# GpSimd's keys and features behind VectorE's SBUF operations, epsilon and causal openings as one block, experts' biases gated on VectorE

## The chip, the cores and the metric

One Trainium2 chip, all 8 cores, each with its own part of the batch (two of sixteen sequences of 64 tokens) and no exchange between cores. The metric is the time of one execution on the device in microseconds, which is that of the slowest core.

## The reference

Four layers on 16 x 64 tokens of width 128, 16 heads of width 8, all float32. `x` is the stream, `ctx` the second input:

```python
# layer 0: self attention (rotary, causal), cross attention on ctx (rotary), feed-forward
x = x + attn(ln(x), ln(x), causal=True) @ wo + bo
x = x + attn(ln(x), ctx) @ wo + bo
x = x + gelu_tanh(ln(x) @ fc1 + b1) @ fc2 + b2
# layer 1: cross attention on ln(ctx), feed-forward
x = x + attn(ln(x), ln(ctx)) @ Wo.T + bo
x = x + silu(x @ W1.T + b1) @ W2.T + b2
# layer 2: the 10 tokens of the highest score are replaced by cross attention's output
x = where(top10(x @ score_w), attn(x, ctx) @ out_w.T + out_b, x)
# layer 3: self attention, cross attention on ln(ctx), 8 experts with the best 2 gated
x = x + attn(ln(x), ln(x)); x = x + attn(ln(x), ln(ctx))
h = ln(x); gates = softmax(top2(h @ router.T + rb))
x = x + sum_e gates[e] * (gelu(h @ fc1[e].T + b1[e]) @ fc2[e].T + b2[e])
```

## The kernel before

Each core holds its 128 tokens as a 128 x 128 tile with the width on the partitions (`stream`, in SBUF), and walks through six attentions (sa0, ca0, ca1, ca2, sa3, ca3), two feed-forwards (ff0, ff1) and the experts. The program is written by hand, one list of instructions for each engine (the blocks `sp`, `pool`, `act`, `dve`, `pe`), and the order in a list is the order of the work; semaphores join the lists. TensorE works in PSUM, ScalarE applies functions, VectorE moves and combines, GpSimd (POOL in rows) prepares SBUF tensors for later stages, and SP's queue loads all weights ahead, in one order.

A norm is made of matmuls: `centre` subtracts the mean (`ps_centred`), ScalarE squares (L418), and `mean_of` sums the squares into `ps_variance` in `close_variance` (L827), which was opened in `open_variance` (L819) with an epsilon from `eps_col`. ScalarE's logarithm and exponential (L412, L414) give `root`, and `features` on VectorE (L592, L594) makes `feat` from it: centred value times gain times root, then plus a bias. Where the centred value has been copied to `centred_sb` (ff0, sa3), both inputs of L592 lie in SBUF.

At the start TensorE multiplies zeros (`keep_warm`, L795) while inputs arrive and while it waits for ScalarE. `score` (L881) multiplies queries with keys for two sequences of two banks each; in sa0 the causal mask is first put into the banks by `mask_scores` (L866), which opens them. VectorE takes row maxima (L610) and subtracts them (L616); the second bank is shifted by ScalarE in four parts (L446), then TensorE transposes bank by bank (L971), ScalarE takes exponentials, and denominators and outputs are multiplied (L988). VectorE inverts the denominators (L634). Behind that the output joins the stream: `open_join` (L804) starts `ps_centred` with the old stream plus bias, which GpSimd has made in `add_bias` (L331), and `join_heads` (L811, L813) adds the heads. `between` puts preparations for the next stage into TensorE's list among the transposes.

GpSimd's list: `spread_keys` (L341) copies keys into four slots, `gain` (L322) scales weights, L366 and L368 make two sets of features of the context. In ca0, VectorE finishes the queries with a sum (L690) and a product with the root (L692), both from SBUF. In ff0, L703 copies the product `w2c` to SBUF ahead of the first product that reads it (L1079), and ScalarE's activations (L460) stand behind a table load (L405).

The experts: TensorE computes a chunk of the next expert's hidden layer (L1152) and a chunk of this expert's output (L1162) in turn, ScalarE applies gelu (L549), VectorE adds gate times output to a running mix (L782, L784). The gates are made once on VectorE (L771). The sum of gate times bias is made on TensorE: the gates are transposed (L1169), ScalarE copies them (L556), and a product with `moe_b2` (L1172) is added in `ps_stream` to the turned stream (L1146); VectorE adds that to the mix ahead of expert 6 (L778).

Of the kernel before, what the change touches and what calls it, by code (L numbers as in the profile page):

```python
# [17 lines left out]
P = 128  # L18
# [82 lines left out]
WARM = {"start": 12, "first square": 3, "first root": 3}  # L101
# [5 lines left out]
def build(nc, x_in, ctx_in, weights, w2t_in, mlp_w, moe_w1, moe_w2, moe_b2, router_w, cols, moe_cols, early, late, out):  # L107
    with ExitStack() as ctx:
# [11 lines left out]
        moe_b2_sb = sb("moe_b2_sb", [EXPERTS, D])  # L120
# [55 lines left out]
        gates_t = sb("gates_t", [EXPERTS, P])  # L176
# [52 lines left out]
        gates_turned, gates_copied, last_ready = sem("gates_turned"), sem("gates_copied"), sem("last_ready")  # L229
# [46 lines left out]
        def _(sp):  # L276
# [15 lines left out]
            sp.dma_start(moe_b2_sb[:, :], moe_b2).then_inc(moe, 16)  # L292
            sp.dma_start(moe1_sb[:, :, :], moe_w1).then_inc(moe, 16)
            sp.dma_start(moe2_sb[:, :, :, :], moe_w2).then_inc(moe, 16)
            sp.wait_ge(mixed, EXPERTS)
# [5 lines left out]
        def _(pool):  # L301
# [65 lines left out]
            add_bias("ca0", small("ca0", "bo"))  # L367
            pool.tensor_scalar(ctx3_feat[:, :], ctx_hat[:, :], col("ctx3", "g"), col("ctx3", "b"), ALU.mult, ALU.add).then_inc(ctx3_ready, 1)  # L368
            gain("ca1", "q")
            add_bias("ff0", col("ff0", "bo"))  # L370
            spread_keys("ca1")
# [27 lines left out]
        def _(act):  # L399
# [143 lines left out]
            for e in range(EXPERTS):  # L543
# [10 lines left out]
                if e == 3:  # L554
                    act.wait_ge(gates_turned, 1)
                    nc.scalar.copy(gates_t[:, :], ps_x[0:EXPERTS, P:2 * P]).then_inc(gates_copied, 1)  # L556
# [3 lines left out]
        def _(dve):  # L560
# [101 lines left out]
            v.memset(eps_col[:, :], LN_EPS).then_inc(sums_made, 1)  # L662

# [5 lines left out]
            v.memset(mean16[:, :], 1.0 / D)  # L669
            v.memset(huge16[:, :], 2.0 ** 113)  # L670
# [104 lines left out]
            for e in range(EXPERTS):  # L775
                if e == EXPERTS - 2:
                    dve.wait_ge(last_ready, 1)
                    link(v.tensor_tensor(mix[:, 0, :], ps_stream, last, ALU.add))  # L778
                    last = mix[:, 0, :]
# [3 lines left out]
                else:  # L783
                    v.scalar_tensor_tensor(mix[:, e + 1, :], ps_e[e % 2][:, 0:D], gates[:, e:e + 1], last, ALU.mult, ALU.add).then_inc(mixed, 1)  # L784
                dve.wait_ge(mixed, e + 1)
# [4 lines left out]
        def _(pe):  # L790
# [72 lines left out]
            def mask_scores(s):  # L863
                later = causal16[:, :].rearrange("p (o k) -> p o k", o=1).broadcast_to([P, SLOTS, SEQ])
                for b in range(s * STRIPS, (s + 1) * STRIPS):
                    mm(ps_s[:, b, 0:SLOTS * SEQ], ident16[:, :], later, start=True, stop=False)  # L866

            def score(name):
                a = ATTNS.index(name)
                opened = name not in ("ca2", "sa3")  # L870
                for s in range(SEQS_CORE):
                    if s == 1 and name == "sa0":
                        mask_scores(1)
# [86 lines left out]
            def attention(name):  # L960
# [36 lines left out]
                if has_norm(name):  # L997
                    open_join(name)
# [293 lines left out]
```

## Time and profile before

| what | value |
|---|---|
| timed runs | 88.29 us, the median of 3 (88.19 to 88.39) |
| profiled execution | 88.94 us, span of its slowest core (core 1) 87.0 us |
| spans of the 8 cores | 85.7 to 87.0 us |
| busy of core 1 | TensorE 79.8 us (92%), weight loads 62.5, ScalarE 47.7, VectorE 43.5, GpSimd 20.9 |
| the chain of waits by engine | TensorE 68%, VectorE 18%, ScalarE 6%, GpSimd 2% |
| DMA | 8.03 MB, the engines busy in the first 13 or 14 of 40 slices of 2.2 us, about 320 GB/s there |

The span reaches from a core's first instruction to its last; the rest of an execution's time lies around it. A busy TensorE isn't one at its peak, since matmuls overlap. Where an engine waits, the row of the instruction behind it names in brackets how long and for whom. The granted clock is a share of full speed (2.4 GHz).

### The profile page before, as it was taken

To read this page: it belongs to the slowest core of one execution; us is meant where nothing else is said; L and a number is where in the kernel's file an instruction comes from. 1 tells how busy PE (TensorE), PEld (TensorE's weight loads), DVE (VectorE), ACT (ScalarE), POOL (GpSimd) and SP (SyncE) were. 2 spreads that over 40 slices of the span, in tenths; PEclk is the share of its full clock that TensorE was granted. 3 is DMA by queue.
4 is the path that set the end of the run, shared out by engine and by line. 5 is a ranking of instruction groups with operands and counts; after the bars stand their busy time and mean duration, and the time that the engine had idled before them with its cause. 6 is when DMAs were issued, how large, how long until landed. Compare 5 with 4: busy or idle time off the path is not lost.

```text
span 87.0 us, 2468 instructions; the slowest of 8 cores (85.7 to 87.0 us)
## 1 busy us (share of the span) xinstructions
PE 79.8 (92%) x1001; PEld 62.5 (72%) x1001; DVE 43.5 (50%) x143; ACT 47.7 (55%) x144; POOL 20.9 (24%) x42
## 2 busy tenths in 40 slices
PE   5999899989987999989999889999999899999980
PEld 4659578756676976659667657765478799998970
DVE  2005697557665245670496569852961373111220
ACT  0524647623828761896865144612634988874650
POOL 3550632991007019007045620002000000000000
PEclk9999999999999999999999999999999999988899
DMA  1799899999999200000000000000000000000001
GB/s 26 152 234 288 223 308 362 269 316 354 316 320 331 117 8 0 0 8 0 0 0 0 8 0 0 0 0 8 0 8 0 0 0 0 0 0 8 0 0 30
DMA packets 2906, 8.03 MB, mean 92 GB/s; under 512 B 712, under 2 KB 1616, under 8 KB 2640
## 3 DMA queue, kind: packets, MB, share of 16 engines
q1 hardware_dynamic: 2464, 7.57, 27.8%
q10 hardware_dynamic: 432, 0.32, 1.8%
q8 instruction: 8, 0.13, 0.6%
q14 instruction: 2, 0.02, 0.1%
HBM read 7.82 MB, written 0.07 MB: 91 GB/s over the span
## 4 chain that ended last, share of the span: by engine, by line
PE 68%; DVE 18%; ACT 6%; issue 3%; POOL 2%; DVEq 0%; POOLq 0%
PE ps_s L1152 9%; PE ps_s L971 7%; PE ps_s L988 5%; PE ps_k L1162 5%; PE ps_s L795 5%; PE ps_q L1162 4%; DVE row_max L610 4%; PE ps_s L881 4%; PE ps_k L827 3%; DVE rden L634 3%; PE ps_x L813 2%; ACT shifted L446 2%; PE ps_k L819 2%; PE ps_x L804 2%; ACT root L414 2%
## 5 line engine op out<-in xcount | busy, mean ns | idle before, releaser
L549 ACT ACTIVATE hid_e<-ps_s,moe_cols_sb 128x128 f32<-128x128 f32 x32 | 11.4, 368 | 3.6 <-PE ps_s L1152 2.0
L1152 PE MATMUL ps_s<-feat,moe_sb 128*128 128x128 f32 x64 | 12.5, 286 | 0.3 <-DVE feat L594 0.3
L446 ACT ACTIVATE shifted<-ps_s,row_max 128x64 f32<-128x64 f32 x24 | 5.6, 315 | 9.5 <-DVE row_max L610 9.5
L610 DVE TENSOR_REDUCE row_max<-ps_s 128x4 f32<-128x256 f32 x24 | 9.0, 416 | 3.2 <-PE ps_s L881 3.2
L1152 PEld LDWEIGHTS ps_s<-feat,moe_sb 128*128 128x128 f32 x64 | 9.9, 201 | 0.6 <-DVE feat L594 0.6
L971 PE MATMUL ps_s<-ident,shifted 128*128 128x128 f32 x48 | 9.3, 297 | 0.5 <-ACT shifted L446 0.2
L454 ACT ACTIVATE probs_t<-ps_s 128x256 f32<-128x256 f32 x24 | 8.7, 386 | 1.8 <-PE ps_s L971 1.8
L405 ACT ACT_TABLE_LOAD x6 | 7.7, 1283 | 2.2 <-issue 2.1
L634 DVE RECIPROCAL rden<-ps_s 128x64 f32<-128x64 f32 x12 | 6.6, 558 | 3.6 <-PE ps_s L988 3.6
L881 PE MATMUL ps_s<-keys,queries 32*64 32x256 f32 x96 | 6.9, 386 | 1.1 <-ACT queries L527 0.4
L971 PEld LDWEIGHTS ps_s<-ident,shifted 128*128 128x128 f32 x48 | 5.0, 144 | 3.0 <-ACT shifted L446 1.1
L616 DVE TENSOR_TENSOR shifted<-ps_s,row_max 128x256 f32<-128x256 f32 x18 | 7.0, 415 | 0.0
L795 PE MATMUL ps_s<-zeros 128*32 128x256 bf16 x31 | 5.9, 344 | 0.9 <-POOL zeros L310 0.9
L418 ACT ACTIVATE squares<-ps_x 128x128 f32<-128x128 f32 x6 | 1.7, 278 | 9.1 <-PE ps_x L813 7.5
L1162 PE MATMUL ps_q<-moe_sb,hid_e 128*128 128x128 f32 x32 | 6.5, 288 | 0.0
L1162 PE MATMUL ps_k<-moe_sb,hid_e 128*128 128x128 f32 x32 | 6.1, 288 | 0.0
L881 PEld LDWEIGHTS ps_s<-keys,queries 32*64 32x64 f32 x96 | 3.2, 130 | 3.6 <-DVE queries L692 0.7
L331 POOL TENSOR_SCALAR stream_next<-stream,cols_sb 128x128 f32<-128x128 f32 x3 | 1.8, 605 | 15.5 <-DVE stream L574 15.5
L574 DVE TENSOR_TENSOR stream<-ps_u,stream_next 128x128 f32<-128x128 f32 x8 | 2.3, 289 | 6.0 <-PE ps_u L1103 2.3
L988 PE MATMUL ps_s<-probs_t,late_sb 128*32 128x64 f32 x192 | 5.1, 224 | 0.0
L1162 PEld LDWEIGHTS ps_q<-moe_sb,hid_e 128*128 128x128 f32 x32 | 5.1, 202 | 0.0
L1162 PEld LDWEIGHTS ps_k<-moe_sb,hid_e 128*128 128x128 f32 x32 | 4.9, 199 | 0.2
(227 smaller groups left out, 154.3 us busy)
## 6 DMA issues: line engine op xcount, KB each, us to landing
moe_sb<-in_moe_w SPq DMA_DIRECT2D x2, 2048.0 KB
w_sb<-in_weights SPq DMA_DIRECT2D x4, 320.0 KB, 9.7
mlp_sb<-in_mlp_w SPq DMA_DIRECT2D x2, 512.0 KB, 9.3
w2t_sb<-in_w2t SPq DMA_DIRECT2D x1, 256.0 KB, 6.4
w_sb<-in_weights SPq DMA_DIRECT2D x1, 256.0 KB, 9.0
w_sb<-in_weights SPq DMA_DIRECT2D x1, 192.0 KB, 5.0
late_sb<-in_late ACTq DMA_DIRECT2D x1, 152.0 KB, 4.5
w_sb<-in_weights ACTq DMA_DIRECT2D x1, 128.0 KB, 2.5
```

The lines of the kernel that those rows point to most:

```text
L405: nc.scalar.preload_act_table_set(name)
L446: ins = nc.scalar.activation(shifted[:, ACT_BANK, keys_t], ps_s[:, ACT_BANK, keys_t], ACT.Identity, bias=row_max[:, ACT_BANK, t:t + 1])
L454: nc.scalar.activation(probs_t[:, b], both, ACT.Exp, scale=SCALE).then_inc(probs_ready, 1)
L549: nc.scalar.activation(hid_e[:, e % 2, c, :], ps_s[:, c, 0:P], ACT.Gelu, bias=moe_cols_sb[:, i:i + 1]).then_inc(expert_active, 1)
L610: v.tensor_reduce(row_max[:, b], scores[b % STRIPS], AX_X, ALU.max, negate=(b == ACT_BANK)).then_inc(row_max_ready, 1)
L634: v.reciprocal(rden[:, s], ps_s[:, s * STRIPS, 0:SEQ]).then_inc(den_inverted, 1)
L795: mm(bank[0:BLOCK_F, WARM_N:2 * WARM_N], zeros16[:, :].broadcast_to([P, BLOCK_F]), zeros16[:, :].broadcast_to([P, WARM_N]), start=True, st ...
L881: ins = mm(ps_s[h * SEQ:(h + 1) * SEQ, s * STRIPS + g, 0:SLOTS * SEQ], queries[r, s], keys[r, a, s].rearrange("p t k -> p (t k)"), start=n ...
L971: ins = nc.tensor.transpose(ps_s[:, b, at:at + HALVES * SEQ], shifted[:, b, j * BLOCK:(j + 1) * BLOCK], ident[:, :])
L988: ins = mm(ps_s[k * BLOCK_F:(k + 1) * BLOCK_F, s * STRIPS + (what is not None), 0:SEQ], cells[:, h * HALF_F:h * HALF_F + BLOCK_F], probs_t ...
L1152: mm(ps_s[:, c, 0:P], moe1_sb[:, e, c * P:(c + 1) * P], feat[:, :], start=True, stop=True).then_inc(expert_hidden, 1)
L1162: ins = mm(ps_e[e % 2][:, 0:D], hid_e[:, e % 2, c, :], moe2_sb[:, e, c, :], start=(c == 0), stop=(c == CH - 1))
```

## The change

On GpSimd, the second set of context features waits for the queries of ca0, and the keys of ca1 wait for the features of ff0. On TensorE, the first centring comes ahead of the epsilon block, with one zero matmul less; the mask opens all four banks before the first scores; the join of sa0 is opened ahead of the values of ca0. On VectorE, two memsets come earlier; and the experts' biases, loaded as one table that is repeated on all partitions, are gated and added up by eight operations, two after each of four mixes, so that the transposed gates, their copy and the product go away.

```diff
-WARM = {"start": 12, "first square": 3, "first root": 3}
+WARM = {"start": 12, "first square": 2, "first root": 3}
...
-        moe_b2_sb = sb("moe_b2_sb", [EXPERTS, D])
+        moe_b2_sb = sb("moe_b2_sb", [P, EXPERTS, D])
...
-        gates_t = sb("gates_t", [EXPERTS, P])
+        gated_b = sb("gated_b", [P, EXPERTS, D])
...
             sp.dma_start(router_sb[:, :], router_w).then_inc(moe, 16)
-            sp.dma_start(moe_b2_sb[:, :], moe_b2).then_inc(moe, 16)
             sp.dma_start(moe1_sb[:, :, :], moe_w1).then_inc(moe, 16)
             sp.dma_start(moe2_sb[:, :, :, :], moe_w2).then_inc(moe, 16)
+            sp.dma_start(moe_b2_sb[:, :, :], moe_b2).then_inc(moe, 16)
...
             add_bias("ca0", small("ca0", "bo"))
+            pool.wait_ge(queries_ready, 2)
             pool.tensor_scalar(ctx3_feat[:, :], ctx_hat[:, :], col("ctx3", "g"), col("ctx3", "b"), ALU.mult, ALU.add).then_inc(ctx3_ready, 1)
             gain("ca1", "q")
             add_bias("ff0", col("ff0", "bo"))
+            pool.wait_ge(feat_ready, 2)
             spread_keys("ca1")
...
-                if e == 3:
-                    act.wait_ge(gates_turned, 1)
-                    nc.scalar.copy(gates_t[:, :], ps_x[0:EXPERTS, P:2 * P]).then_inc(gates_copied, 1)
...
             v.memset(eps_col[:, :], LN_EPS).then_inc(sums_made, 1)
+            v.memset(mean16[:, :], 1.0 / D)
+            v.memset(huge16[:, :], 2.0 ** 113)
...
             v.tensor_copy(ident16[:, :], ident[:, :])
-            v.memset(mean16[:, :], 1.0 / D)
-            v.memset(huge16[:, :], 2.0 ** 113)
...
                 if e == EXPERTS - 2:
-                    dve.wait_ge(last_ready, 1)
-                    link(v.tensor_tensor(mix[:, 0, :], ps_stream, last, ALU.add))
+                    dve.wait_ge(bias_gated, EXPERTS)
+                    link(v.tensor_tensor(mix[:, 0, :], gated_b[:, EXPERTS - 1, :], last, ALU.add))
...
+                if 1 <= e < 5:
+                    for i in (2 * e - 2, 2 * e - 1):
+                        if i == 0:
+                            dve.wait_ge(stream_turned, 1)
+                            so_far = ps_stream
+                        else:
+                            dve.wait_ge(bias_gated, i)
+                            so_far = gated_b[:, i - 1, :]
+                        v.scalar_tensor_tensor(gated_b[:, i, :], moe_b2_sb[:, i, :], gates[:, i:i + 1], so_far, ALU.mult, ALU.add).then_inc(bias_gated, 1)
...
-            def mask_scores(s):
+            def mask_scores():
-                for b in range(s * STRIPS, (s + 1) * STRIPS):
+                for b in range(BANKS):
                     mm(ps_s[:, b, 0:SLOTS * SEQ], ident16[:, :], later, start=True, stop=False)
...
-                    if s == 1 and name == "sa0":
-                        mask_scores(1)
...
                     mm(ps_u[:, 2 * P:3 * P], mean_of[:, :], ctx_squares[:, :], start=True, stop=True).then_inc(ctx_variance_ready, 1)
+                    pe.wait_ge(folds_act_copied, 1)
+                    open_join("sa0")
                     project_values("ca0", ctx_sb, ps_q[:, 3 * P:4 * P])
-                    pe.wait_ge(folds_act_copied, 1)
...
-                if has_norm(name):
+                if has_norm(name) and name != "sa0":
                     open_join(name)
...
             pe.wait_ge(sums_made, 1)
-            open_variance()
             pe.wait_ge(centre_made, 1)
             pe.wait_ge(x_loaded, 16)
             mm(ps_centred, centre[:, :], x_first[:, :], start=True, stop=True).then_inc(centred_ready, 1)
+            open_variance()
             keep_warm(WARM["first square"], ps_s[:, 3])
...
-            mm(ps_stream, stream[:, :], ident[:, :], start=True, stop=False)
+            mm(ps_stream, stream[:, :], ident[:, :], start=True, stop=True).then_inc(stream_turned, 1)
...
-                if e == 2:
-                    pe.wait_ge(gates_ready, 1)
-                    nc.tensor.transpose(ps_x[0:EXPERTS, P:2 * P], gates[:, :], ident[:, :]).then_inc(gates_turned, 1)
-                if e == 4:
-                    pe.wait_ge(gates_copied, 1)
-                    mm(ps_stream, gates_t[:, :], moe_b2_sb[:, :], start=False, stop=True).then_inc(last_ready, 1)
...
-        "moe_b2": a["L3_xattn_e_fc2_b"],
+        "moe_b2": np.broadcast_to(a["L3_xattn_e_fc2_b"][None], (P, EXPERTS, D)),
```

Where instructions move, TensorE's order at the scores of sa0 was this before (`causal` is the mask, `gained_sb` a weight for ca0, and the count at a row's end is that of equal rows in a run):

```order
L866 MATMUL ps_s<-causal,ident 128x256 x2
L881 MATMUL ps_s<-keys,queries 64x256 x4
L866 MATMUL ps_s<-causal,ident 128x256 x2
L881 MATMUL ps_s<-keys,queries 64x256 x4
L887 MATMUL ps_x<-gained_sb,centre 128x128
```

and is this now, with lines numbered some ten higher:

```order
L877 MATMUL ps_s<-causal,ident 128x256 x4
L890 MATMUL ps_s<-keys,queries 64x256 x8
L896 MATMUL ps_x<-gained_sb,centre 128x128
L909 MATMUL ps_x<-cols_sb,w_sb 128x1
L909 MATMUL ps_x<-cols_sb,turned_sb 128x1
```

All four masks now stand ahead of the eight score matmuls, which follow each other.

GpSimd's order from the context features of ca0 to the keys of ca1 was this before, with its waits (`ctx_feat` is both sets of context features, `keys` in the last row the keys of ca1):

```order
L366 TENSOR_SCALAR ctx_feat<-ctx_hat,cols_sb 128x128 [waits ctx_hat_ready]
L331 TENSOR_SCALAR stream_next<-stream,small_sb 128x128 [waits stream_copied]
L368 TENSOR_SCALAR ctx_feat<-ctx_hat,cols_sb 128x128
L322 TENSOR_SCALAR gained_sb<-w_sb,cols_sb 128x128 [waits w_loaded_ca1]
L331 TENSOR_SCALAR stream_next<-stream,cols_sb 128x128 [waits stream_copied]
L341 TENSOR_TENSOR keys<-keys_raw,early_sb 128x512 [waits keys_raw_ready]
```

and is this now:

```order
L366 TENSOR_SCALAR ctx_feat<-ctx_hat,cols_sb 128x128 [waits ctx_hat_ready]
L331 TENSOR_SCALAR stream_next<-stream,small_sb 128x128 [waits stream_copied]
L370 TENSOR_SCALAR ctx_feat<-ctx_hat,cols_sb 128x128 [waits queries_ready]
L322 TENSOR_SCALAR gained_sb<-w_sb,cols_sb 128x128 [waits w_loaded_ca1]
L331 TENSOR_SCALAR stream_next<-stream,cols_sb 128x128 [waits stream_copied]
L341 TENSOR_TENSOR keys<-keys_raw,early_sb 128x512 [waits keys_raw_ready,feat_ready]
```

No instruction changed its place in this list; two of them wait for one semaphore more.

On VectorE, the mixes of the experts followed each other directly; this is the order now from the first mix on (`gated_b` is the running sum of gated biases, `moe_b_sb` the bias table, `ps_u` in its first row the turned stream):

```order
L783 TENSOR_SCALAR mix<-ps_q,gates 128x128 [waits expert_out,gates_ready]
L785 SCALAR_TENSOR_TENSOR mix<-ps_k,gates,mix 128x128 [waits expert_out,mixed]
L795 SCALAR_TENSOR_TENSOR gated_b<-moe_b_sb,gates,ps_u 128x128 [waits stream_turned]
L795 SCALAR_TENSOR_TENSOR gated_b<-moe_b_sb,gates,gated_b 128x128 [waits bias_gated]
L785 SCALAR_TENSOR_TENSOR mix<-ps_q,gates,mix 128x128 [waits expert_out,mixed]
L795 SCALAR_TENSOR_TENSOR gated_b<-moe_b_sb,gates,gated_b 128x128 [waits bias_gated] x2
```

Two bias operations stand between a mix and the next, four times.

## Rows read from the trace of the kernel before

**Rows 1.** The list of cores: span in us, mean granted TensorE clock.

```profile
core 6: 86.3 us, clock 1.000
```

**Rows 2.** The chain of waits on core 6, its start: start us, length us, what.

```profile
3.62 0.73 PE ps_k L819 x2
4.34 0.43 PE ps_x L1016 x2
4.77 0.75 PE ps_s L795 x3
...
6.25 0.63 PE ps_s L795 x3
```

**Rows 3.** The same chain at the scores of sa0.

```profile
10.42 0.14 issue
10.56 0.66 PE ps_s L881 x8
11.22 0.32 PE ps_s L866 x2
...
13.29 0.28 PE ps_s L971 x2
```

**Rows 4.** The timeline of core 6 there: start, busy us, engine, what [idle <- releaser].

```profile
10.56 0.66 PE L881 MATMUL ps_s<-keys,queries 32*64 32x256 f32 x8 [0.32 <-DVE queries L601]
...
12.03 0.93 ACT L446 ACTIVATE shifted<-ps_s,row_max 128x64 f32<-128x64 f32 x4 [1.00 <-DVE row_max L610]
```

**Rows 5.** The timeline of core 6 at the queries of ca0.

```profile
18.50 0.61 POOL L331 TENSOR_SCALAR stream_next<-stream,small_sb 128x128 f32<-128x128 f32 x1
18.79 0.29 DVE L690 TENSOR_TENSOR rope_q<-rope_q 128x128 f32<-128x128 f32 x1
...
19.09 0.44 POOL L368 TENSOR_SCALAR ctx_feat<-ctx_hat,cols_sb 128x128 f32<-128x128 f32 x1
19.21 0.46 DVE L692 TENSOR_TENSOR queries<-rope_q,root 128x128 f32<-128x128 f32 x1
```

**Rows 6.** The timeline of core 6 at the features of ff0.

```profile
26.95 1.04 POOL L341 TENSOR_TENSOR keys<-keys_raw,early_sb 128x512 f32<-128x512 f32 x1
...
27.26 1.28 ACT L405 ACT_TABLE_LOAD   x1
...
27.34 0.80 DVE L592 SCALAR_TENSOR_TENSOR feat_a<-centred_sb,cols_sb,root 128x128 f32<-128x128 f32 x1 [0.86 <-ACT root L414]
...
28.37 0.68 DVE L703 COPY w2c_sb<-ps_q 128x512 f32<-128x512 f32 x1
...
29.04 1.14 ACT L460 ACTIVATE hid<-ps_s,cols_sb 128x128 f32<-128x128 f32 x4 [0.50 <-PE ps_s L1075]
```

**Rows 7.** Tile feat_a on core 1: ns min/median/max, first and last start.

```profile
L592 DVE SCALAR_TENSOR_TENSOR feat_a<-centred_sb,cols_sb,root x2: 347/570/794, 27.1 to 52.0; 128x128 f32<-128x128 f32 x2
```

**Rows 8.** The chain of waits on core 6 among the experts.

```profile
75.11 0.11 PE ps_x L1169
75.22 0.22 PE ps_k L1162 x2
...
78.79 0.41 PE ps_u L1172 x2
79.20 0.42 PE ps_k L1162 x2
```

**Rows 9.** The timeline of VectorE on core 6: a mix.

```profile
75.00 0.35 DVE L784 SCALAR_TENSOR_TENSOR mix<-ps_q,gates,mix 128x128 f32<-128x128 f32 x1 [1.44 <-PE ps_q L1162]
```

**Rows 10.** Windows of core 6: stretch, length, busy by engine, clock, DMA, GB/s.

```profile
72.00:74.00 2.00, 2.00 (x20) 2.00 (x20) 0.87 (x3) 1.68 (x6) 0.00 (x0) 1.00 0.00 0
```

**Rows 11.** Windows of core 1, the same columns.

```profile
77.00:82.50 5.50, 5.50 (x41) 5.21 (x40) 1.01 (x4) 3.29 (x10) 0.00 (x0) 0.82 0.01 3
```

**Rows 12.** The timeline of core 6 at the end of sa0.

```profile
14.87 1.16 DVE L634 RECIPROCAL rden<-ps_s 128x64 f32<-128x64 f32 x2 [0.22 <-PE ps_s L988]
...
15.28 1.04 POOL L341 TENSOR_TENSOR keys<-rope_k,early_sb 128x512 f32<-128x512 f32 x1
```

More of the change, by code:

```diff
@@ L228, in build @@
         logits_ready, middle_ready, tanh_ready, gates_ready = sem("logits_ready"), sem("middle_ready"), sem("tanh_ready"), sem("gates_ready")
-        gates_turned, gates_copied, last_ready = sem("gates_turned"), sem("gates_copied"), sem("last_ready")
+        stream_turned, bias_gated = sem("stream_turned"), sem("bias_gated")
         expert_hidden, expert_active, expert_out, mixed = sem("expert_hidden"), sem("expert_active"), sem("expert_out"), sem("mixed")
@@ L1042, in _ @@
             pe.wait_ge(mask_made, 1)
-            mask_scores(0)
+            mask_scores()
             pe.wait_ge(keys_act_spread, 1)
```

## The prediction

> **What bounds the kernel now.** I read the list of cores first, then the chain of waits, then the timeline around each place that the diff touches. The list of cores picks the execution to count in: the profiled run took 88.94 us, 1.94 us more than the 87.0 us span of its slowest core, core 1. That core lost clock late (granted clock 0.82 for 5.5 us [rows 11]), which costs 5.5 x 0.18 = 1.0 us. Core 6 kept 1.00 throughout and spans 86.3 us [rows 1]; 86.3 + 1.94 = 88.24 us, which is the median of the timed runs (88.29 us) to 0.05. So the sum is made on core 6, and set against 88.29 us.
>
> In the chain the reader is to see a single thread that hops between engines in the attention stages and stays on TensorE in the expert stage. What counts is whether an instruction that goes away stands in that thread. Five places do or may.
>
> **A, the start.** TensorE works through these rows without a pause. Of its two levels (1.2 and 2.4 GHz) the three zero matmuls at 4.77 us show the lower one, 0.25 us each; the next three, from 6.25 us, take 0.63 together, so the rise falls among them [rows 2] (the granted clock reads 1.00 all along; this is read from durations). The first f32 pair after the zeros takes 0.73, the second 0.43, whichever it is; putting the centring ahead of the epsilon block therefore removes no work, but lets ScalarE square 0.4 us earlier beside it. The engine itself then remains the limit up to the variance, and it has one zero matmul less: 0.25 us at the low level. As the engine is busy from the same moment in both kernels, I expect the rise at the same moment, and the saving is then at the high level: two matmuls of 256 columns take 0.32 there [rows 3], so 0.16 each. I take 0.15; ends 0.25 and, should one more matmul fall before the rise, 0.25 - 0.16 = 0.09 lost.
>
> **B, the causal openings.** Two of the four mask matmuls stood between the scores of the two sequences, 0.32 us in the chain [rows 3]. They move ahead of the first scores, where TensorE idles 0.32 us waiting for the queries [rows 4]: they just fit. Behind the scores the saving meets another limit: the second bank's transposes wait for ScalarE's four shifts, which end at 12.03 + 0.93 = 12.96 us [rows 4], while the transposes start at 13.29 [rows 3]. That leaves 0.33 less the hand-over; the one hand-over to TensorE in these rows is 0.14 [rows 3]. So B lies between 0.19 and 0.32; I take 0.27, nearer the row that is really removed. The early centring opening before the values of ca0 only swaps neighbours: the same four groups of matmuls run before the join, and the join was behind them, not behind the heads. Nothing, and the same if that cover went, since a matmul group is neither added nor dropped.
>
> **C, keys behind the features.** The features of ff0 took 0.80 us on VectorE [rows 6], against 0.35 for the same form (centred copy and root, both in SBUF) in sa3 [rows 7]. GpSimd's keys ran from 26.95 to 27.99 us, and the features ended 0.15 after them, at 28.14 [rows 6]. With GpSimd waiting until the features are done, 0.45 us goes. Is there room? ScalarE's first activation sat idle 0.50 us before it [rows 6], its table load being done at 28.54, so up to 0.50 can pass. The keys are next wanted by the scores of ca1, behind the whole feed-forward; GpSimd's following instruction waits for the stream of ff0 in any case. C = 0.45, ends 0 (see the first rival) and 0.50.
>
> **D, a context feature behind the queries.** The same pattern in ca0: queries of two SBUF tensors took 0.46 us, ending 0.14 after GpSimd's feature (19.09 + 0.44 = 19.53), while a sum of the same shape took 0.29 just before [rows 5]. D = 0.17. What now waits on GpSimd, that feature and one gain, is used only behind ff0; ends 0 and 0.17. That sum (18.79 us) ran unharmed although GpSimd was adding a bias (18.50 to 19.11) [rows 5]; so that addition, which stays where it is, is not expected to hold the queries. The Trainium skill (SBUF — State Buffer, Who interferes with whom) says that a VectorE instruction with two SBUF inputs fully blocks behind a GpSimd instruction that reads SBUF; by that rule the sum would have ended near 19.26, and D would be 0.10 and the total 0.07 less. The row disagrees, and I go by the row.
>
> **E, the biases.** The expert stage is TensorE's: 2.00 of 2.00 us busy, ScalarE 1.68 [rows 10]. Three pieces leave its chain: the transpose of the gates, 0.11; the bias product, 0.41; and the matmul behind it, which takes 0.42 instead of 0.22 [rows 8]. Together 0.11 + 0.41 + 0.20 = 0.72 us at full clock; ScalarE's copy of the gates goes too, beside that. In return VectorE gets eight operations, two after each of the mixes 1 to 4. One mix takes 0.35, and 1.44 us of idle time stands before it [rows 9]; two of 0.35 fit. The later addition keeps its place and only reads SBUF. Without that cover a mix would be late, and TensorE waits for the mix of two experts earlier, so another expert's eight pairs, 8 x 0.22 = 1.8 us [rows 8], lie between. The bias table grows from 4 to 512 KB and goes to the end of SP's queue: at the 320 GB/s of the table above some 1.6 us more behind transfers that end near 30 us, for a wait just ahead of the experts (rows 8 are their middle, at 75 us). Nothing. E = 0.72, which is also its upper end, since no more leaves; the lower end is the transpose alone, 0.11.
>
> The sum: 0.15 + 0.27 + 0.45 + 0.17 + 0.72 = 1.76 us; 88.29 - 1.76 = 86.53, so 86.5 us. The five stand one after another in the same thread, so they add. Of the profiled execution, were it to lose the same clock, it would make 88.94 - 1.76 = 87.2.
>
> **The rivals.** *VectorE's next copy takes the stall.* The keys now run beside the copy of w2c, 0.68 us [rows 6]. If GpSimd held it as it held the features, the keys would end at 28.03 + 1.04 = 29.07; the copy would end 0.15 later or, held from its start, 0.68 later, 29.75. The first product that reads it is due when the first activation is done, at 29.04 - 0.45 + 0.29 = 28.9 [rows 6], so it would come 0.3 to 0.85 late: C turns to between +0.15 and -0.4, 86.8 to 87.4 us. Against it: the two reciprocals, which read PSUM as that copy does, took their 0.58 each (1.16) although the second lay under another block of GpSimd keys (from 15.28, 1.04 us) [rows 12]. Chance 0.08.
>
> *VectorE becomes the limit among the experts.* If a bias operation took 0.80, as the features did, a pair would need 1.6 of 1.44 us, and four pairs would run 0.64 late: 87.2 us. Against it: GpSimd has nothing to do there. Chance 0.04.
>
> *Slower: the clock falls among the experts.* Core 1 ran 77.0 to 82.5 us at 0.82, between its two levels, in the middle of the unbroken expert matmuls [rows 11]. The change makes that stage denser still. If the timed runs, which by the sum on core 6 have none of it, lost clock over the whole stage, 64 pairs of 0.22 or 14 us [rows 8], it would cost 14 x 0.18 = 2.5 us: 89.0 us. It decides from 1.76 / 0.18 = 9.8 us on. For it: one die did it here. Against it: it ended by itself, other cores with the same work kept 1.00 [rows 10], and the stage becomes shorter. Chance 0.05. The Trainium skill (TensorE: Matmul & The Clock Gate, Part 1: The HAM clock gate) describes a limit on peak current that takes a whole die to 13/16 under dense matmuls and holds it while the load lasts; by that rule this rival would be the rule, and the trace agrees on the level (0.82) and the die, not on the holding.
>
> That the waits don't do what they say can be left out: in the order of GpSimd they stand right at the two instructions that overlapped.
>
> **How the numbers follow.** The forecast, with all five terms within their ends, has 0.79; the rivals 0.08, 0.04 and 0.05; a start whose clock rises late, or several terms at their low ends at once, the remaining 0.04. Low end: A 0.25, B 0.32, C 0.50, D 0.17, E 0.72 make 1.96 and 86.33, less 0.1 for the spread of the timed runs (88.19 to 88.39); high end: most of the first rival's reach, and the second's 87.2. So 86.2 to 87.2. Faster by over 0.2% (about what this kernel's measurement can tell from no change, 0.18 us) 0.93, within it 0.02, slower 0.05.
>
> **What would show it.** In the changed profile: the variance matmul of sa0 0.2 us or more earlier against the start; sixteen score matmuls in one run of about 1.2 us and no mask among them; features of ff0 at 0.35 and queries of ca0 at 0.29; the w2c copy still 0.68; no matmul into ps_u among the experts, all pairs 0.22 on a core at clock 1.00, and VectorE's pairs done before the next mix. Wrong would be: the same 0.80 elsewhere on VectorE, TensorE idle before an expert's product for want of a mix, or a last stage at a clock below 1 on both dies.

## The result and the profile after

The change took 86.88 to 88.61 us in four runs (88.4, 86.88, 88.61, 86.97; median 87.69) against 88.34 us before. In the first and third a single core ends about 2 us behind the median core (a lagging core); the ratio is of the two others, called undisturbed below: 0.9842, 95% interval 0.9816 to 0.9867, so 86.9 us for 88.3. The forecast was 86.5, range 86.2 to 87.2. The lagging core is a matter of its own, which the experiments take up first.

The profiled run is one with a lagging core, 88.4 us. The list of cores shows which:

```profile
core 3: 86.4 us, clock 1.000
...
core 6: 84.4 us, clock 0.997
```

Core 3 alone stands out (the medians of the dies are 84.6 and 84.5); core 6, on which the sum was made, is 1.9 us shorter than in the kernel before [rows 1] (its 0.997 falls behind its last matmul). The chain of waits on core 6 (start us, length us, what):

```profile
4.77 0.54 PE ps_s L806 x2
5.31 0.46 PE ps_k L838 x2
5.77 0.43 PE ps_s L806 x3
...
9.40 0.46 PE ps_s L877 x4
9.95 0.66 PE ps_s L890 x8
10.64 0.77 DVE row_max L611 x2
11.43 0.94 ACT shifted L450 x4
12.41 0.44 PE ps_s L982 x2
...
67.11 1.16 PE ps_s L1163 x8
```

These answer to [rows 2, 3]. Two zero matmuls stand where three did, and the masks (L877) lie ahead of the scores (L890) in one block; behind the scores the chain now leaves TensorE, for VectorE's maxima and ScalarE's shifts, and comes back to a pair of transposes of 0.44. The same chain on core 3:

```profile
5.31 0.73 PE ps_k L838 x2
6.04 0.75 PE ps_s L806 x3
...
9.65 0.43 PE ps_k L1043 x2
...
10.40 0.22 PE ps_q L1046 x2
...
11.54 0.46 PE ps_s L877 x4
12.00 0.66 PE ps_s L890 x8
```

It is the same work, with the three zeros behind the variance at 0.75 instead of 0.43: TensorE stayed at its lower level, where a pair of f32 matmuls takes 0.43, until the first one at 0.22 shows the higher level at 10.4 us. On core 6 the zeros at 5.77 us are fast already. So the scores start 2.05 us later on core 3, and nothing behind makes that good.

The timeline of core 6 at the queries of ca0, at the features of ff0 and, on VectorE, among the experts (start, busy us, engine, what, idle before and its releaser):

```profile
18.08 0.29 DVE L691 TENSOR_TENSOR rope_q<-rope_q 128x128 f32<-128x128 f32 x1
...
18.50 0.29 DVE L693 TENSOR_TENSOR queries<-rope_q,root 128x128 f32<-128x128 f32 x1
...
18.89 0.44 POOL L370 TENSOR_SCALAR ctx_feat<-ctx_hat,cols_sb 128x128 f32<-128x128 f32 x1 [0.51 <-DVE queries L693]
...
26.45 0.35 DVE L593 SCALAR_TENSOR_TENSOR feat_a<-centred_sb,cols_sb,root 128x128 f32<-128x128 f32 x1 [0.86 <-ACT root L418]
26.91 0.29 DVE L595 TENSOR_SCALAR feat<-feat_a,cols_sb 128x128 f32<-128x128 f32 x1
27.11 0.68 DVE L704 COPY w2c_sb<-ps_q 128x512 f32<-128x512 f32 x1
...
27.25 1.16 PE L1086 MATMUL ps_s<-feat,mlp_sb 128*128 128x128 f32 x8 [0.21 <-DVE feat L595]
27.28 1.04 POOL L341 TENSOR_TENSOR keys<-keys_raw,early_sb 128x512 f32<-128x512 f32 x1 [1.19 <-DVE feat L595]
...
73.73 0.35 DVE L785 SCALAR_TENSOR_TENSOR mix<-ps_q,gates,mix 128x128 f32<-128x128 f32 x1 [0.78 <-PE ps_q L1173]
74.00 0.73 DVE L795 SCALAR_TENSOR_TENSOR gated_b<-moe_b_sb,gates,gated_b 128x128 f32<-128x128 f32 x2
...
82.05 0.35 DVE L785 SCALAR_TENSOR_TENSOR mix<-ps_k,gates,mix 128x128 f32<-128x128 f32 x1 [0.82 <-PE ps_k L1173]
```

Against [rows 5, 6]: queries 0.29 instead of 0.46, features 0.35 instead of 0.80, GpSimd behind both, and the w2c copy 0.68 as ever under the keys. A pair of bias operations takes 0.73 among the experts, and the mix ahead of it still found 0.78 us of idle time where [rows 9] show 1.44. From the experts' first matmul to the end of the last mix: 67.11 to 82.40, 15.29 us. The chain of the kernel before on core 6 has 68.37 to 84.38 for it, 16.01 us:

```profile
68.37 1.16 PE ps_s L1152 x8
...
84.03 0.35 DVE mix L784
```

### The profile page after: what moved, and what is told of

It reads as the page before. It is cut to its first block, busy times and chain, and to the rows that moved or that the text cites. A ratio compares the mean times of both kernels' runs of the same rounds, so it can differ in the third digit from the quotient of the medians.

```text
span 86.4 us, 2468 instructions; the slowest of 8 cores (83.8 to 86.4 us)
## 1 busy us (share of the span) xinstructions
PE 80.0 (93%) x997; PEld 63.1 (73%) x997; DVE 45.3 (52%) x151; ACT 47.5 (55%) x143; POOL 20.9 (24%) x42
## 4 chain that ended last, share of the span: by engine, by line
PE 69%; DVE 16%; ACT 7%; issue 3%; POOL 2%; DVEq 0%; POOLq 0%
PE ps_s L1163 9%; PE ps_s L982 7%; DVE row_max L611 5%; PE ps_s L999 5%; PE ps_s L806 5%; PE ps_q L1173 4%; PE ps_k L1173 4%; PE ps_k L838 4%; PE ps_s L890 3%; ACT shifted L450 3%; DVE rden L635 3%; PE ps_x L824 2%; ACT root L418 2%; PE ps_k L830 2%; PE ps_x L815 2%
## 5 line engine op out<-in xcount | busy, mean ns | idle before, releaser
L1163 PE MATMUL ps_s<-feat,moe_sb 128*128 128x128 f32 x64 | 12.0, 277 | 0.3 <-DVE feat L595 0.3
L890 PE MATMUL ps_s<-keys,queries 32*64 32x256 f32 x96 | 6.7, 384 | 0.7 <-ACT queries L531 0.4
L890 PEld LDWEIGHTS ps_s<-keys,queries 32*64 32x64 f32 x96 | 3.4, 131 | 2.9 <-ACT queries L531 0.7
L999 PE MATMUL ps_s<-probs_t,values 128*32 128x64 f32 x192 | 4.9, 220 | 0.0
L806 PEld LDWEIGHTS ps_s<-zeros 128*32 128x32 bf16 x30 | 3.1, 118 | 2.4 <-POOL zeros L310 0.9
```

The costliest lines, as they stand in the source:

```text
L806: mm(bank[0:BLOCK_F, WARM_N:2 * WARM_N], zeros16[:, :].broadcast_to([P, BLOCK_F]), zeros16[:, :].broadcast_to([P, WARM_N]), start=True, st ...
L890: ins = mm(ps_s[h * SEQ:(h + 1) * SEQ, s * STRIPS + g, 0:SLOTS * SEQ], queries[r, s], keys[r, a, s].rearrange("p t k -> p (t k)"), start=n ...
L999: ins = mm(ps_s[k * BLOCK_F:(k + 1) * BLOCK_F, s * STRIPS + (what is not None), 0:SEQ], cells[:, h * HALF_F:h * HALF_F + BLOCK_F], probs_t ...
L1163: mm(ps_s[:, c, 0:P], moe1_sb[:, e, c * P:(c + 1) * P], feat[:, :], start=True, stop=True).then_inc(expert_hidden, 1)
```

## The experiments

**Which part of the start brings the lagging core?** The change removes a zero matmul and swaps two steps. Counted as lagging are runs in which a core stands 1.6 us or more above the run's median core.

The change with three zero matmuls behind the epsilon block, and with one:

```diff
-WARM = {"start": 12, "first square": 2, "first root": 3}
+WARM = {"start": 12, "first square": 3, "first root": 3}
```

```diff
-WARM = {"start": 12, "first square": 2, "first root": 3}
+WARM = {"start": 12, "first square": 1, "first root": 3}
```

> The changed kernel with three zero matmuls again ahead of the first variance (centring still ahead of epsilon). In the profile of the change one core kept TensorE at its lower level until 10.1 us while seven rose between 4.0 and 6.8, and that core alone made 86.4 us against 84.5; two of its four runs have such a core. Theory 1 (the missing zero matmul lets a core miss the rise): no run has a core more than 1.2 us behind the median core, all runs 86.9 to 87.2 (one more zero matmul, +0.15). Theory 2 (the new order of centring and epsilon does it): about half of the runs still have one, at 88.4 to 88.7. Theory 3 (chance, as likely in the kernel before, which had none in four runs): lagging cores in a few runs of both kernels.

> The changed kernel with only one zero matmul ahead of the first variance. Theory 1 (fewer zeros, more missed rises): most of the runs have a lagging core, 88.2 to 88.6; runs without one 86.7 to 86.9. Theory 2 (the order) and theory 3 (chance): no more lagging cores than in the change, where 2 of 4 runs had one.

The change with the order of before (e3); and the kernel before with the new order and two zeros and nothing else (e4), whose edit is the same lines the other way round, with "first square" from 3 to 2:

```diff
             pe.wait_ge(sums_made, 1)
+            open_variance()
             pe.wait_ge(centre_made, 1)
             pe.wait_ge(x_loaded, 16)
             mm(ps_centred, centre[:, :], x_first[:, :], start=True, stop=True).then_inc(centred_ready, 1)
-            open_variance()
```

> The changed kernel with the epsilon block again ahead of the centring, and two zero matmuls. Theory 1 (the zero): lagging cores as in the change, in about half of the runs. Theory 2 (the order): none, all runs 86.8 to 87.1. In the profile the first variance starts at the same moment as in the change within 0.05 us on cores that are still at the lower level then, since the same matmuls run ahead of it; on cores that have risen by then it may wait for the squares, up to 0.2 us later.

> The kernel before with the new start alone: centring ahead of epsilon and two zero matmuls. Theories 1 and 2: lagging cores as in the change, in about half of the runs, these at 89.7 to 90.0 us; the others 88.1 to 88.25 (0.1 to 0.2 gained). Another part of the change at fault, or chance: no lagging core, all runs 88.1 to 88.25.

And, in the next group of runs, the change with five zeros (e5):

```diff
-WARM = {"start": 12, "first square": 2, "first root": 3}
+WARM = {"start": 12, "first square": 5, "first root": 3}
```

> The change, with five zero matmuls behind the epsilon block instead of two. Theory 1 (the number of zeros ahead of the first variance decides on how many cores TensorE stays at its lower level past 7 us): no core, or at most 1 of 48, lags its run's median core by over 1.2 us; every undisturbed run stands between 86.9 (the change's undisturbed runs; all of the price hidden) and 86.9 + 3 x 0.25 = 87.65 us, most likely 87.3, with a run-to-run spread under 0.5 us. Rival (the lag is chance and has nothing to do with the zeros, or comes from the order or from the denser stage behind): 2 to 4 of 48 cores lag again, as with two and with three zeros.

Ratios to the kernel before (95% interval) are of the undisturbed runs, except for e2, where every run has a lagging core:

| run | zeros, first step | runs with a lagging core | ratio |
|---|---|---|---|
| e2 | 1, centring | 6 of 6 | 1.0009 (0.9984 to 1.0034) |
| the change | 2, centring | 2 of 4 | 0.9842 (0.9816 to 0.9867) |
| e3 | 2, epsilon | 2 of 6 | 0.9855 (0.9820 to 0.9890) |
| e4, start alone | 2, centring | 4 of 6 | 0.9981 (0.9936 to 1.0026) |
| e1 | 3, centring | 2 of 6 | 0.9850 (0.9809 to 0.9891) |
| e5 | 5, centring | 1 of 5 | 0.9914 (0.9893 to 0.9934) |
| the kernel before | 3, epsilon | 1 of 49 | |

(One more run of the kernel before, at 96.69 us, lost the clock of a die and counts for nothing here.) e4 has nothing but the new start, and lags in four runs of six, up to 89.82 us, where the kernel before, leaving out that run, did once in ten beside it. So the start is enough. The zeros matter: with one, every run lags, and in the old order two zeros (e3) lag in 2 of 6 runs, three in 2 of 80 (counted at the end of this section). The order alone does not decide it, as e3 shows; whether it adds to it is open: e1 lags in 2 of 6, and e9 below, which differs from e1 by the order alone, in 0 of 6. Four zeros did not end the lag (core 6 of e6 below has its first score at 12.40 us), nor did five (one core of 40), so the expectation that it goes away with zeros failed. In every lagging core that was profiled in the runs of the table the cause is the same late rise; why fewer zeros keep more cores at the lower level is not shown. The chain of waits on core 1 of e2:

```profile
5.82 0.75 PE ps_s L806 x3
6.57 0.73 PE ps_q L871 x2
```

The zeros behind the variance again take 0.75. A zero's price in undisturbed runs: e5's 87.51 less 86.9, for three more, 0.20 each, between the 0.16 and 0.25 of the prediction.

**Do C and D come from GpSimd's waits, and why?**

The change without the two waits (e8):

```diff
-            pool.wait_ge(queries_ready, 2)
...
-            pool.wait_ge(feat_ready, 2)
```

And the kernel before with ff0's features reading the centred values from PSUM (e7), for which the join that overwrites them opens behind the hidden matmuls:

```diff
-                v.scalar_tensor_tensor(feat_a[:, :], centred_sb[:, :] if name in ("ff0", "sa3") else ps_centred, col(name, "g"), root[:, :], ALU.mult, ALU.mult).then_inc(feat_a_ready, 1)
+                v.scalar_tensor_tensor(feat_a[:, :], centred_sb[:, :] if name == "sa3" else ps_centred, col(name, "g"), root[:, :], ALU.mult, ALU.mult).then_inc(feat_a_ready, 1)
...
-            pe.wait_ge(centred_copied, 1)
-            open_join("ff0")
             pe.wait_ge(logs_ready, 3)
...
+            pe.wait_ge(centred_copied, 1)
+            open_join("ff0")
```

> The change without GpSimd's two new waits (for the queries of ca0 and for the features of ff0). Theory: the features take 0.80 us again and the queries 0.46, TensorE's matmul behind the features then starts 0.03 behind their end instead of 0.11, and C and D are given back together: 0.38 + 0.16 = 0.54 us, undisturbed runs at 86.9 + 0.54 = 87.4 us. Rival (with another start, the keys no longer meet the features, and the gain was the start's or the experts'): features at 0.35 and 86.9 us.

> The kernel before, with ff0's features reading the centred values from PSUM instead of their SBUF copy, and TensorE opening the next join only behind them (some 0.4 us more of TensorE's work in the chain behind the features). GpSimd's keys still start while the features run. If VectorE is held only where two of its inputs lie in SBUF: the features take 0.35 to 0.45 us instead of 0.80, and end before GpSimd's keys do. If GpSimd holds any VectorE operation with an SBUF input: 0.7 to 0.85 us again, ending some 0.15 behind the keys. The kernel's time says little here (about 88.3 us, plus or minus 0.4).

e8: two of four runs without a lagging core, 87.38 and 87.42, ratio 0.9901 (0.9872 to 0.9931): C and D given back, as expected. In its timeline of core 6 the queries of ca0 take 0.48 us again; the features and the next line, beside GpSimd's keys:

```profile
26.08 1.04 POOL L341 TENSOR_TENSOR keys<-keys_raw,early_sb 128x512 f32<-128x512 f32 x1
...
26.47 0.80 DVE L591 SCALAR_TENSOR_TENSOR feat_a<-centred_sb,cols_sb,root 128x128 f32<-128x128 f32 x1 [0.86 <-ACT root L416]
...
27.30 0.29 DVE L593 TENSOR_SCALAR feat<-feat_a,cols_sb 128x128 f32<-128x128 f32 x1
```

e7, the same place with one of the two tensors in PSUM:

```profile
26.83 1.04 POOL L341 TENSOR_TENSOR keys<-keys_raw,early_sb 128x512 f32<-128x512 f32 x1
...
27.22 0.35 DVE L592 SCALAR_TENSOR_TENSOR feat_a<-ps_x,cols_sb,root 128x128 f32<-128x128 f32 x1 [0.86 <-ACT root L414]
27.67 0.29 DVE L594 TENSOR_SCALAR feat<-feat_a,cols_sb 128x128 f32<-128x128 f32 x1
```

The keys lie over the features from start to end, and these take 0.35. So it is two SBUF tensors that GpSimd holds up, and reading one of them from PSUM does what the wait does. From the end of the root to the first hidden matmul e7 has 27.12 to 28.01, 0.89 us, and the change 26.35 to 27.25, 0.90. Its single run took 87.89 us.

**What is B worth, and can its rest be had?**

The kernel before with the masks as one block and nothing else (e10):

```diff
-            def mask_scores(s):
+            def mask_scores():
...
-                for b in range(s * STRIPS, (s + 1) * STRIPS):
+                for b in range(BANKS):
...
-                    if s == 1 and name == "sa0":
-                        mask_scores(1)
...
-            mask_scores(0)
+            mask_scores()
```

And the change with ca0's two key projections between bank 0 and bank 1, with four zeros (e6) and with two (e11):

```diff
                 if name == "sa0" and at == 1:
                     fold_bias("ca0", "bo", 2).then_inc(folds_made, 1)
-                if name == "sa0" and at == 2:
                     mm(ps_k[:, P:2 * P], weight("ca0", "k"), ctx_sb[:, :], start=True, stop=True)
```

> The kernel before with the causal openings as one block ahead of the first scores and nothing else. By the profile of the change B is 0.11: the stretch from the first score to the first head product falls from 3.89 to 3.78 us and the undisturbed runs from 88.29 to 88.1 to 88.2. By the prediction's B it is 0.27: 3.6 and 88.0. Rival (the block of four no longer fits before the queries and delays the first score): no gain or a loss, 88.3 to 88.5.

> The change, with four zero matmuls, and in sa0 the two key projections of ca0 moved from between the transposes of bank 1 and bank 2 to between those of bank 0 and bank 1, where TensorE waits for ScalarE's second shift. If B came out at 0.11 instead of 0.27 because an isolated pair of transposes behind an idle TensorE takes 0.44 and the keys then still follow, the stretch from the first score to the first head product falls from 3.78 to 3.4 to 3.65 us, and the kernel stands 0.1 to 0.35 below the kernel of five zeros of this call, less one zero's price (0.16 to 0.25) more: 86.8 to 87.1 us in undisturbed runs. If instead the limit is ScalarE's chain of four shifts whatever stands between, the stretch stays at 3.7 to 3.8. Lagging cores: at most 1 of 48 by theory 1.

> The change with ca0's key projections between the transposes of bank 0 and bank 1, and with the change's own two zero matmuls (the earlier run had four). There TensorE stood 1.2 to 2.3 us at the last score matmul of ca0 on four cores with nothing in the profile that released it. If the place goes by the position in TensorE's program, two instructions fewer ahead of it move the idle stretch two matmuls on, to the product of ca1's weights behind the scores, or away; if it goes by the order of the keys itself, it stays at the last score of ca0, at 1.2 to 2.3 us on several cores. First score to first head product 3.70 to 3.75 us in any case. Time 86.8 us without the idle stretch, 88 to 90 with it.

By the timeline, first score to first head product takes 3.81 to 3.83 us on the eight cores before, 3.71 in the change and 3.70 to 3.72 in e10; no core of the kernel before overlaps with one of the others. B is 0.11. e10's runs say no more than that they don't contradict it: 0.9985 (0.9969 to 1.0001). The timeline of TensorE on core 6, at the second bank's transposes and the first head product before (its first score starts at 10.56 [rows 4]):

```profile
13.00 0.28 PE L900 MATMUL ps_x<-cols_sb,w_sb 128*128 128x1 f32 x2
13.15 0.41 PE L971 MATMUL ps_s<-ident,shifted 128*128 128x128 f32 x2
...
14.37 0.43 PE L988 MATMUL ps_s<-probs_t,late_sb 128*32 128x64 f32 x16
```

and from the first score on after:

```profile
9.95 1.09 PE L890 MATMUL ps_s<-keys,queries 32*64 32x256 f32 x16
...
12.41 0.44 PE L982 MATMUL ps_s<-ident,shifted 128*128 128x128 f32 x2
...
13.66 0.43 PE L999 MATMUL ps_s<-probs_t,late_sb 128*32 128x64 f32 x16
```

Before, TensorE does not wait for the transposes' input at all; another matmul stands right ahead of them.

Moving the keys gained nothing, 3.71 to 3.72 in e6 and in e11, so the 3.4 to 3.65 expected of e6 failed: on core 0 of e6 the shifts of the second bank end at 12.19 us, but its transposes start at 12.55, behind the keys, so the move takes ahead of them what it frees behind them. It also lost much elsewhere: 1.0103 (1.0055 to 1.0150) and, from three runs on the chip whose clock falls (see the next part), 1.0162 (1.0119 to 1.0206). The timeline of TensorE on core 3 of e6, and then on core 6 of e11:

```profile
19.41 1.08 PE L890 MATMUL ps_s<-keys,queries 32*64 32x256 f32 x15
21.71 0.37 PE L890 MATMUL ps_s<-keys,queries 32*64 32x256 f32 x1 [1.22 <-issue]
```

```profile
18.42 1.09 PE L890 MATMUL ps_s<-keys,queries 32*64 32x256 f32 x16
19.44 0.38 PE L900 MATMUL ps_x<-centre,w_sb 128*128 128x128 f32 x1
20.76 0.27 PE L900 MATMUL ps_x<-centre,w_sb 128*128 128x128 f32 x1 [0.94 <-issue]
```

"Issue" is time in which the engine waited for nothing that the profile shows. In e6 it falls ahead of the sixteenth score of ca0, on four cores, 1.22 to 2.31 us; with two zeros fewer, on one core, 0.94 us, ahead of the second pass of the product two matmuls on. So in this one pair of runs the place goes by the position in TensorE's program, as expected of one of the two theories, and not by what the matmul needs. Why the change itself, with as many instructions ahead of that place, shows no such stretch is open.

**Are E, and the change with the old start, worth their sum?**

e12 is the kernel before with the experts' part of the change and nothing else (the bias table, its place in SP's queue, the operations on VectorE, and what leaves TensorE and ScalarE: those lines of the diff above, as they stand). e9 is the change with the start of before, that is the lines of e3 and

```diff
-WARM = {"start": 12, "first square": 2, "first root": 3}
+WARM = {"start": 12, "first square": 3, "first root": 3}
```

> The kernel before with the experts' biases gated on VectorE and nothing else. Theory: E is 0.72 by itself, undisturbed runs at 88.29 - 0.72 = 87.57 us (87.5 to 87.65), from the start of the experts to the end of the last mix 15.29 us against 16.01, and the larger transfer of the bias table costs nothing: the experts start at the same time as in the kernel before. Rival 1 (the table's 512 KB delay the weights of the stages before, or the experts): experts later by 0.1 or more, 87.7 us or more. Rival 2 (part of E comes from the other parts): 15.4 us or more. Lagging cores: as in the kernel before, at most 1 of 48.

> The change with the kernel before's start: the epsilon block ahead of the centring and three zero matmuls; all else as changed. Theory (the start, not the parts behind it, brings the cores that stay at the lower level): at most 1 of 48 cores lags its run's median core by over 1.2 us, as in the kernel before (1 of some 200), and undisturbed runs stand at 86.9 + A = 87.05 us (86.9 to 87.15), so the median of all runs is about 0.6 below the change's 87.69. Rival (the order and the zeros are innocent; what follows, the block of openings or the later memsets, brings the lag): 2 or more of 48 lag, as in the change.

Both came out at a different time than expected: e12 at 88.18 us (87.81 to 89.35), ratio 0.9982 (0.9967 to 0.9997), and e9 at 87.87 (87.65 to 87.96), 0.9946 (0.9929 to 0.9962). Both were taken on one chip in one group of runs, and there e9's four cores of die 0 have a clock of 0.982 to 0.992 in all six runs, and e12 at least one pair of neighbouring cores of that die at 0.992 or less in eleven of twelve; e10 (12 runs) and the kernel before (23 runs) keep 0.998 or more on every core beside them. The windows of core 1 of e12 (stretch, length, busy by engine, clock, DMA share, GB/s), and the ends of its chain:

```profile
76.00:80.00 4.00, 4.00 (x36) 4.00 (x35) 1.93 (x6) 3.18 (x9) 0.00 (x0) 0.93 0.00 0
80.00:84.00 4.00, 3.69 (x29) 3.50 (x27) 1.20 (x4) 2.21 (x6) 0.00 (x0) 0.87 0.01 4
```

```profile
68.19 1.16 PE ps_s L1159 x8
...
81.94 0.27 PE ps_s L1159 x2
...
82.74 0.96 PE ps_k L1169 x8
83.80 0.35 DVE mix L781
```

And of core 6, on the other die, the chain:

```profile
68.22 1.16 PE ps_s L1159 x8
...
81.44 0.22 PE ps_s L1159 x2
...
82.11 0.96 PE ps_k L1169 x8
83.17 0.35 DVE mix L781
```

Core 6 needs 15.30 us from the first expert matmul to the end of the last mix, core 1 15.96: a pair of matmuls takes 0.27 instead of 0.22 from 78.7 to 82.7 us, where the granted clock is 0.81 (80 to 82 us), and the last eight take 0.96 on both cores again: 0.66 us. E's 0.72 are there on the one die and nearly gone on core 1 of the other, and the slower die sets the time. The larger table cost nothing: from the hidden matmuls of ff0 to the experts core 6 of e12 has 28.39 to 68.22, 39.83 us, and before 39.86. The start did what was expected of it: none of e9's runs has a lagging core. In die 1 alone the slowest of its four cores has a median span of 85.2 us in e9 and 85.6 in e12, against 86.3 before: 1.1 and 0.7 less, where 1.24 and 0.72 were expected. With one lagging run of e12 (a second one has a core 1.5 us above the median), none of e9, e10 and e7, and one before, the old start lags in 2 of 80 runs.

## Why the prediction was right, and where it was not

- **A, 0.15.** The size was about right: a zero measured 0.20, and the first scores start at 9.99 us on average over the eight cores before and at 9.86 over the seven after without core 3, though single cores differ by up to 1 us. The step "I expect the rise at the same moment in both kernels" failed. Each core rises at its own moment, between 4.0 and 10.4 us after the change, and what stands at the start changes how many cores rise late: two of the change's four runs pay 2 us for a gain of 0.15. The prediction had this as part of a remainder of 0.04.
- **B, 0.27.** The term was mis-sized: 0.11. The limit was the one foreseen: ScalarE's shifts now end at 12.36 on core 6 and the second bank's transposes start behind them at 12.41. What failed is the room in front of it. The prediction took 13.29 [rows 3] for the start of these transposes before; but the chain counts a matmul from the end of the one ahead of it, and in the timeline the pair runs from 13.15, that is 0.19 and not 0.33 behind the end of the shifts at 12.96 [rows 4]. Less the 0.05 from the shifts to the transposes, 0.14 is left. Counted from the first score, the pair starts 2.59 us later before and 2.46 after, and ends 3.00 and 2.90 later (0.41 and 0.44 long).
- **C, 0.45.** Measured 0.37: the features lost 0.45, but the next line starts 0.11 behind their end (26.80 to 26.91) instead of 0.03. e7 has the same gap (0.10) without GpSimd's wait, so it is not the wait's; nor does it go with every short feature step, since in sa3 the same two lines take 0.34 and follow each other after 0.04 (core 6 of the change, 51.01 to 51.39). Its cause is open. e8 gave C and D back, which settles that they are the waits'.
- **D, 0.17.** Measured 0.17 (0.46 to 0.29). The Trainium skill (SBUF — State Buffer, Summary: rules for kernel authors) says that of a VectorE instruction with two SBUF inputs and a GpSimd instruction that reads SBUF, the second to issue blocks fully until the first finishes. e7 and e8 bear out the two inputs as the condition; "fully" is not borne out: the sum at 18.08, with two SBUF inputs, took 0.29 under GpSimd's addition from 17.78 to 18.39, as before, as far as the spans on GpSimd, which are rough, can tell.
- **E, 0.72.** Measured 0.72 in the profile (16.01 to 15.29), at full clock.
- **The sum.** With A as forecast, 0.15 + 0.11 + 0.37 + 0.17 + 0.72 = 1.52, 88.29 - 1.52 = 86.77; measured 86.9. On core 6 itself the last mix ends 1.98 us earlier (84.38 to 82.40), near the forecast 1.76 by luck: 0.61 of it comes from the start (first score at 10.56 and 9.95), as this core rose late before, among the zeros at 6.25 [rows 2].
- **The rivals.** The w2c copy did not take the stall (0.68 under the keys), and VectorE did not become the limit (0.78 us idle left). The fall of the clock among the experts did not show in the change's own runs, but it did in every run of e9 and nearly every one of e12. There the prediction's chance of 0.05 was too low; its price was too high: not the whole stage at 2.5 us but some 4 us of it at 0.66, less than the change gains, so that the sign stayed. What it weighed against the rival, that the stage becomes shorter, did not help; on that chip the kernel before, with its gate transpose and bias product among the experts, kept its clock, and the one without them did not. That these pieces keep the clock up is not shown by this: the kernel before, which has them, lost it in its own profiled execution, on all four cores of die 0 (0.984 to 0.988 over the span, core 1 in [rows 11]). Which of the removed or added pieces does it on that chip was not tried. The Trainium skill (TensorE: Matmul & The Clock Gate, Part 1: The HAM clock gate) says that a peak-current limit takes a whole die to 13/16 under dense matmuls and holds it while the load lasts. The traces agree on the level (0.81); against the holding, core 1 of e12 runs its last eight matmuls at full clock (0.96 us, as on core 6), and against the whole die, cores 2 and 3 kept 1.00 there while 0 and 1 fell.

So the forecast of the time held, with two terms smaller than written (B and C) and two costs beside them that it had nearly left out: a late rise in some runs, and on one chip, in e9 and e12, a falling clock. No version tried here is shown to beat the change's undisturbed 86.9; e9, which never lags, was measured only where the clock fell.

## What to carry to other kernels

When a saving is bounded by the next limit, read the room in front of that limit from the start of the waiting instruction in the timeline, not from the chain of waits, which counts from the end of the matmul ahead: here 0.19 us of room was taken for 0.33, and 0.11 came of it instead of 0.27. A VectorE operation on two SBUF tensors under a GpSimd one is worth looking for (0.80 instead of 0.35), and either a wait on GpSimd's side or one operand from PSUM ends it. On eight cores, count the cores that lag and read the clock on both dies beside the median: a gain of some 0.15 us at the start cost 2 us in two of four runs, and a gain of 0.72 on one die was 0.05 on a core of the other.

## What the runs showed of the hardware beside this

- TensorE's rise from 1.2 to 2.4 GHz differs by core within one run, and is not in the granted clock, which reads 1.00 on core 3 throughout; only durations show it (zeros 0.25 or 0.14 each).
- In the profiled run of e12 the granted clock among the experts fell for a pair of neighbouring cores: 0.991 over the span for 0 and 1, 1.00 for 2 and 3; other runs of e12 have it the other way round. In e9 all four fell (0.985 to 0.991).
- TensorE stood 0.94 to 2.31 us ahead of an instruction with nothing that released it, on four cores of e6 and one of e11, at a place that moved by two matmuls when two were taken away ahead of it. The Trainium skill (Runtime: NRT & Kernel Launch, Instruction fetch mechanics) has each engine's program fetched in blocks over a DMA queue of its own, mostly hidden; here the DMA share was 0.90 to 1.08 around the stall, and the profile lists eight packets on a queue of kind "instruction", which fits; but the change, which shows no such stretch, has 0.92 to 1.10 and the same eight packets, and no run shows the fetch itself.
